# Two attention layers and a routed feed-forward: the order of maximum, residual add, bias add and powers changed on VectorE and GpSimd

## What was changed

On VectorE the first maximum of a pair goes ahead of the residual add. On GpSimd the output-bias add goes from the end of the second pair to the start of the first pair of a block (it now waits for the normalise of block b+2), and the layer norm's power goes behind the second pair's first subtraction. The final layer norm's means and variances are only stored by GpSimd; for the first 60 tiles VectorE works out the inverse deviations once, at the end of attention, by an integer seed and three Newton steps. In the cross layer the biases of q and k are no longer added by a matmul of six bf16 rows; ScalarE adds them while copying from PSUM, in two copies each, for even and odd columns.

```diff
             def project(t, src, signal, into=front_ps):
                 out = into[:, :, :].rearrange("p t c -> p (t c)")
                 att, i = t // 2, t % 2
-                if att:
-                    pe.matmul(out, bt[:, 4 * att + i, :], rows[:, :], start=True, stop=False)
                 pe.matmul(out, w_in[:, att, i, :], src[:, :, :].rearrange("d t c -> d (t c)"),
-                          start=(att == 0), stop=True).then_inc(signal, 1)
+                          start=True, stop=True).then_inc(signal, 1)
...
             def evacuate_k(b, att):
...
-                    act.activation(k_sb[:, :], src, ACT.Copy).then_inc(s_ke, 1)
+                    if isinstance(b, int) and b == BLOCKS:
+                        act.wait_ge(s_xcol, 3)
+                    for odd in range(2):
+                        ins = act.activation(k_sb[:, :].rearrange("p (c o) -> p c o", o=2)[:, :, odd],
+                                             src.rearrange("p (c o) -> p c o", o=2)[:, :, odd],
+                                             ACT.Identity, bias=x_col[:, odd, 1:2])
+                    ins.then_inc(s_ke, 1)
...
             def evacuate_q(b, par, att, src=front_ps):
...
-                    act.activation(q_sb[par][:, :, :], src[:, :, :], ACT.Copy, scale=HD ** -0.5).then_inc(s_qe, 1)
+                    for odd in range(2):
+                        ins = act.activation(q_sb[par][:, :, :].rearrange("p t (c o) -> p t c o", o=2)[:, :, :, odd],
+                                             src[:, :, :].rearrange("p t (c o) -> p t c o", o=2)[:, :, :, odd],
+                                             ACT.Identity, bias=xq_col[:, odd:odd + 1], scale=HD ** -0.5)
+                    ins.then_inc(s_qe, 1)
...
             def cross_tables():
...
-                dve.wait_ge(s_tab, 1)
+                dve.wait_ge(s_tab, 2)
+                dve.tensor_copy(x_col[:, 0, :], b_col[:, 3:5]).then_inc(s_xcol, 1)
+                dve.tensor_tensor(x_col[:, 1, :], b_col[:, 3:5], sym_col[:, :], ALU.add).then_inc(s_xcol, 1)
+                dve.wait_ge(s_xcol, 2)
+                dve.tensor_scalar(xq_col[:, :], x_col[:, :, 0], HD ** -0.5, None, ALU.mult).then_inc(s_xcol, 1)
...
                     add_bias(n, h, 0, b, par, att)
                     if h == 0 and far is not None:
                         normalise(b + 2, par, far)
+                    maximum(n, h, 0)
                     if not (first and u < 2):
                         residual(n - 2, b - 1, att)
-                    maximum(n, h, 0)
                     add_bias(n, h, 1, b, par, att)
                     maximum(n, h, 1)
...
             residual(n - 2, 2 * BLOCKS - 1, 1)
...
+            dve.wait_ge(s_mean3, BLOCKS - 1)
+            link(dve.tensor_scalar(ve3[:, :], stat3[:, 0:EARLY, 1], EPS, None, ALU.add))
+            link(dve.tensor_scalar(half3[:, :], ve3[:, :].bitcast(I32), 1, None, ALU.logical_shift_right))
+            link(dve.tensor_scalar(y3[0][:, :], half3[:, :], -1.0, float(0x5f3759df), ALU.mult, ALU.add))
+            for i in range(3):
+                y = y3[i % 2][:, :].bitcast(F32)
+                last = rstd3[:, 0:EARLY] if i == 2 else y3[1 - i % 2][:, :].bitcast(F32)
+                link(dve.scalar_tensor_tensor(out=y3a[:, :], in0=y, scalar=-0.5, in1=y, op0=ALU.mult, op1=ALU.mult))
+                link(dve.tensor_tensor(y3b[:, :], y3a[:, :], ve3[:, :], ALU.mult))
+                link(dve.scalar_tensor_tensor(out=last, in0=y3b[:, :], scalar=1.5, in1=y, op0=ALU.add, op1=ALU.mult))
             normalise_out(n - 1)
             residual(n - 1, 2 * BLOCKS - 1, 1)
...
-            def final_deviation(j):
+            def keep_final(j):
                 pool.wait_ge(s_stat3, j + 1)
-                after(pool, s_rstd3, j)
                 passed(pool, s_passed_g)
-                pool.tensor_tensor(mean3[:, bass.ds(j * BLOCK, BLOCK)], mv3[:, :, 0], nil[:, :],
+                pool.tensor_tensor(stat3[:, bass.ds(j * BLOCK, BLOCK), :], mv3[:, :, :], nil[:, :, :],
                                    ALU.add).then_inc(s_mean3, 1)
-                pool.tensor_scalar(vareps3[:, :], mv3[:, :, 1], EPS, 1.0, ALU.add, ALU.mult).then_inc(s_veps3, 1)
-                pool.wait_ge(s_veps3, j + 1)
-                pool.tensor_tensor(rstd3[:, bass.ds(j * BLOCK, BLOCK)], vareps3[:, :], mhalf[:, :],
-                                   ALU.pow).then_inc(s_rstd3, 1)
...
                     near, next_stats = att_of(b + 1, att), att_of(b + 3, att)
+                    if h == 0 and near is not None:
+                        if att_of(b + 2, att) is not None:
+                            pool.wait_ge(s_ln, b + 3)
+                        add_out_bias(b + 1, near)
                     if h == 1 and near is not None:
                         spread_k(b + 1, 1 - par)
+                    subtract_max(n, h, 0)
                     if h == 1 and next_stats is not None:
                         inverse_deviation(b + 3, 1 - par)
-                    subtract_max(n, h, 0)
                     if h == 0 and near:
                         mask_bias(b + 1, 1 - par)
                     if h == 1 and att == 1 and not (static and b < BLOCKS + 2):
-                        final_deviation(b - BLOCKS - 2)
+                        keep_final(b - BLOCKS - 2)
                     subtract_max(n, h, 1)
-                    if h == 1 and near is not None:
-                        add_out_bias(b + 1, near)
```

More of the change, by code:

```diff
@@ L120, in build @@
         empty = sb("empty", [P, REC])
-        mean3 = sb("mean3", [P, TILES])
+        stat3 = sb("stat3", [P, TILES, 2])
+        mean3 = stat3[:, :, 0]
         rstd3 = sb("rstd3", [P, TILES])
-        attention(nc, a, x_all, cst, w1, w2, s_we, empty, mean3, rstd3)
+        attention(nc, a, x_all, cst, w1, w2, s_we, empty, stat3, rstd3)
         sh = dict(experts_of=sb("experts_of", [P, ROUTED // ROUND], I32), w1=w1, w2=w2, mean3=mean3, rstd3=rstd3)
@@ L126, in build, with attention @@
         experts(nc, a, cst, sh)
-def attention(nc, a, x_all, cst, w1, w2, s_we, empty, mean3, rstd3):
+def attention(nc, a, x_all, cst, w1, w2, s_we, empty, stat3, rstd3):
     ctx = ExitStack()
@@ L144, in attention @@
         b_out = sb("b_out", [P, 2, D])
-        b_col = sb("b_col", [P, 3])
+        b_col = sb("b_col", [P, 5])
+        sym_col = sb("sym_col", [P, 2])
+        x_col = sb("x_col", [P, 2, 2])
+        xq_col = sb("xq_col", [P, 2])
         q_bias = sb("q_bias", [P, 1])
@@ L172, in attention @@
         mhalf = sb("mhalf", [P, BLOCK])
-        nil = sb("nil", [P, BLOCK])
+        nil = sb("nil", [P, BLOCK, 2])
+        EARLY = (BLOCKS - 1) * BLOCK
+        ve3 = sb("ve3", [P, EARLY])
+        half3 = sb("half3", [P, EARLY], I32)
+        y3 = [sb(f"y3{i}", [P, EARLY], I32) for i in range(2)]
+        y3a = sb("y3a", [P, EARLY])
+        y3b = sb("y3b", [P, EARLY])
         rstd = [sb(f"rstd{i}", [P, BLOCK]) for i in range(2)]
@@ L176, in attention @@
         mv3 = sb("mv3", [P, BLOCK, 2])
-        vareps3 = sb("vareps3", [P, BLOCK])
         xn = sb("xn", [P, BLOCK, D])
@@ L254, in attention @@
         s_bcol = sem("s_bcol")
+        s_xcol = sem("s_xcol")
         s_bin = sem("s_bin")
@@ L264, in attention @@
         s_mean3 = sem("s_mean3")
-        s_veps3 = sem("s_veps3")
-        s_rstd3 = sem("s_rstd3")
+        s_newton = sem("s_newton")
         s_passed_p = sem("s_passed_p")
@@ L376, in project_symmetry @@
                     mm = pe.matmul(out_ps[0:8, 0:D], sym_at[:, i, :], w_sym[:, i, :], start=(i == 0), stop=(i == 2))
+                for i in range(2):
+                    mm = pe.matmul(out_ps[:, 3 * P + i:3 * P + i + 1], w_sym[:, i, :], sym_in[:, :], start=True, stop=True)
                 mm.then_inc(s_symps, 1)
@@ L463, in values @@
                     if isinstance(n, int) and n == 0:
-                        pe.wait_ge(s_tab, 1)
+                        pe.wait_ge(s_tab, 2)
                         pe.wait_ge(s_fold, 1)
@@ L738, in final_stats @@
                 dve.wait_ge(s_bn3, BLOCK * (j + 1))
-                after(dve, s_veps3, j)
                 after(dve, s_mean3, j)
@@ L766, in _ @@
             fold_value_bias()
+            dve.tensor_copy(sym_col[:, :], out_ps[:, 3 * P:3 * P + 2]).then_inc(s_tab, 1)
             dve.tensor_copy(tab[:, 1, :], out_ps[0:8, 0:D]).then_inc(s_tab, 1)
@@ L797, in _, with link @@
             residual(n - 2, 2 * BLOCKS - 1, 1)
+            done = [0]
+            def link(ins):
+                done[0] += 1
+                ins.then_inc(s_newton, 1)
+                dve.wait_ge(s_newton, done[0])
+            dve.wait_ge(s_mean3, BLOCKS - 1)
[8 more added lines that the diff above has]
+                link(dve.scalar_tensor_tensor(out=last, in0=y3b[:, :], scalar=1.5, in1=y, op0=ALU.add, op1=ALU.mult))
             normalise_out(n - 1)
@@ L804, in _ @@
             pool.memset(mhalf[:, :], -0.5).then_inc(s_mhalf, 1)
-            pool.memset(nil[:, :], 0.0).then_inc(s_mhalf, 1)
```

(9 more changed lines are left out.)

## The computation

```python
# x, ctx: (128, 64, 128) f32, 16 heads of 8
x = x + self_attention(layernorm(x))          # scores/sqrt(8), causal, decay -(i - j)
x = x + cross_attention(kv=ctx, q=layernorm(x), mask)
#   q, k, v = cat(input, (pos % 2) * Wsym) @ W + b   -> W[0:128] part, plus a row that odd positions add
#   logits = (q k' + bias(distance, parity)) / sqrt(8); softmax; @ Wo + bo
x = x + moe(layernorm(x))                     # 8 experts, capacity 1024 tokens each, gelu
```

## The kernel as it stood

| | before |
|---|---|
| median of 3 runs | 904.45 us |
| the profiled execution's own time | 904.66 us |
| its span | 902.7 us |
| TensorE busy | 624.6 us (69%) |
| VectorE busy | 673.6 us (75%) |
| ScalarE busy | 504.5 us (56%) |
| GpSimd busy | 581.3 us (64%) |

### One profiled run, no edit

How to read it: one execution, slowest core, us unless ns; L and a number is a source line. 1 busy time by engine, 2 the same in 40 slices (tenths; PEclk the granted TensorE clock), 3 DMA queues, 4 the chain that set the end, 5 groups by cost and what they waited for, 6 DMA issues and landing times. The chain is left out here.

```text
span 902.7 us, 34400 instructions
## 1 busy us (share of the span) xinstructions
PE 624.6 (69%) x13129; PEld 463.0 (51%) x13129; DVE 673.6 (75%) x1760; ACT 504.5 (56%) x1017; POOL 581.3 (64%) x578
## 2 busy tenths in 40 slices
PE   7769898988988888888878888778102000079991
PEld 3557666666666666566656666533001000068881
DVE  6768989989997889888888887676996422256761
ACT  4547777777776666666766677536000234255650
POOL 5838788787886778878888788600000577637775
PEclk9989999999999999999999999879555555579996
DMA  8960000000001000000000030000000222245550
GB/s 237 319 164 6 0 0 0 0 0 0 0 2 27 16 18 16 14 25 15 13 13 24 14 95 2 3 1 0 0 0 0 75 102 104 94 122 159 162 146 23
DMA packets 50487, 45.41 MB, mean 50 GB/s; under 512 B 13209, under 2 KB 45411, under 8 KB 50428
## 3 DMA queue, kind: packets, MB, share of 16 engines
q1 hardware_dynamic: 45052, 31.94, 13.1%
q0 software_dynamic: 5376, 12.66, 4.0%
HBM read 22.41 MB, written 22.68 MB: 50 GB/s over the span
## 5 line engine op out<-in xcount | busy, mean ns | idle before, releaser
L861 POOL TENSOR_TENSOR logit<-logit,top 128x1024 f32<-128x1024 f32 x128 | 243.0, 1902 | 115.5 <-DVE top L718 115.3
L601 ACT ACTIVATE probT<-probT_ps 128x512 f32<-128x512 f32 x256 | 139.3, 595 | 80.0 <-PE probT_ps L455 79.2
L455 PE MATMUL probT_ps<-cst,logit 128*128 128x128 f32 x1024 | 141.0, 282 | 41.3 <-ACT logit L596 40.2
L596 ACT ACTIVATE logit<-logit 128x1024 f32<-128x1024 f32 x128 | 135.9, 1062 | 47.6 <-POOL logit L861 46.3
L718 DVE TENSOR_REDUCE top<-logit 128x16 f32<-128x1024 f32 x128 | 155.7, 1217 | 2.2
L455 PEld LDWEIGHTS probT_ps<-cst,logit 128*128 128x128 f32 x1024 | 112.4, 142 | 77.3 <-issue 62.3
L1061 POOL DMA_INDIRECT slots<-record,slot_of x64 | 61.7, 964 | 128.6 <-DVE record L1347 109.3
L468 PEld LDWEIGHTS out_ps<-v_bd,probT 128*32 128x32 f32 x8192 | 83.6, 111 | 59.2 <-issue 43.2
L468 PE MATMUL out_ps<-v_bd,probT 128*32 128x18 f32 x8192 | 96.8, 187 | 17.2 <-issue 8.3
L1441 POOL DMA_INDIRECT out<-res,token x72 | 71.3, 990 | 38.0 <-DVE res L1544 20.0
L1457 PE MATMUL f_xT_ps<-cst,f_record 128*128 128x128 f32 x72 | 21.7, 302 | 102.9 <-DMA f_record<-slots 102.5
(11 more groups left out here) (197 smaller groups left out, 1191.3 us busy)
## 6 DMA issues: line engine op xcount, KB each, us to landing
slots<-empty SPq DMA_DIRECT2D x1, 9288.0 KB, 38.0
f_record<-slots SPq DMA_DIRECT2D x72, 129.0 KB
ctx_in<-in_ctx SPq DMA_DIRECT2D x16, 256.0 KB, 2.8
w<-in_L_ffn_W SPq DMA_DIRECT2D x16, 128.0 KB, 2.5
out<-res,token POOLq DMA_INDIRECT x72
slots<-record,slot_of POOLq DMA_INDIRECT x64, 2.6
cst<-in_cst SPq DMA_DIRECT2D x1, 924.0 KB, 7.5
x_all<-in_x SPq DMA_DIRECT2D x2, 256.0 KB, 3.7
```

The costliest lines, as they stand in the source:

```text
L455: mm = pe.transpose(probT_ps[:, m, :], logit[2 * w + t][:, 2 * m:2 * m + 2, :], ident)
L596: act.activation(logit[2 * w + t][:, :, :], logit[2 * w + t][:, :, :], ACT.Exp).then_inc(s_prob, 1)
L601: act.activation(probT[t][:, 4 * half:4 * half + 4, :], probT_ps[:, 4 * half:4 * half + 4, :], ACT.Copy).then_inc(s_pTe, 1)
L861: pool.tensor_tensor(logit[2 * w + t][:, :, :], logit[2 * w + t][:, :, :], top[2 * w + t][:, :].unsqueeze(2).to_broadcast([P, HEADS, SEQ]) ...
```

## Expected

It took VectorE to set the pace in attention, TensorE just behind, with at most 53 us of wait to win: 60%, 32 us, less 1 us for the tail, gives 904.5 - 31 = 873 us, range 859 to 890.

## Timing with the edit

Change in run time: -4.1%.

The changed kernel takes 868.44 us (median of 4 runs, 867.03 to 871.41) against 904.24 us for the kernel before in the same session: ratio 0.9593, 95% interval 0.9567 to 0.9619, so it is 4.1% faster. The profiled execution has a span of 866.2 us against 902.7 us, 36.5 us less.

A forecast was written before the change was run, and what follows sets the result against it.

The forecast's parts named there:

- The ring of in-order queues: In attention: maximum, subtraction, exponential, transposes, projection, residual, next maximum wait in a circle; the residual add waits 53.4 us in total.
- VectorE's work stays, so at most 53 us can go.: In attention, VectorE's busy time was taken as unchanged, so only the residual add's wait, at most 53 us, could go.
- lie beside the path: New ScalarE copies per cross block and tiny steps at start and tail: off the path, or costing 1 to 3 us once.
- I take 60%, 32 us: Share of VectorE's 53 us wait in attention taken as gained; part of the rest returns as other waits.
- the forecast of 31 us: Whole gain forecast: 32 us of the residual add's wait, less 1 us for the tail.
- VectorE sets the pace and TensorE is just behind it.: In attention, VectorE and TensorE busy 163.57 and 164.11 of 190 us (self), 168.78 and 161.79 (cross).
- exposes some 0.2 us: Before an even pair's first subtraction, GpSimd's 1.41 us bias add runs beside the 1.21 us maximum, exposing some 0.2 us.
- The forecast's way to a slower end: Residual still waits; bias add's whole 1.41 us precedes a subtraction in 32 blocks; a third of 45 us seen, 919 us; slower 0.04.

## Review

### Why the prediction was right, and where it was not

The forecast was 873 us in a range of 859 to 890, and faster with a chance of 0.91; 868.44 us was measured, 4.6 us below the forecast. The direction and the size held. Not every step did. The main cause of the gain is the order of two instructions on VectorE: with the first maximum of each pair ahead of the residual add, and nothing else changed, the kernel took 888.04 us, 18.8 of the 36.8 us less.

- **The ring of in-order queues was the main cause. Right.** The forecast said that the first maximum of a pair paid for VectorE's wait for the output projection two pairs back, and that this projection stood behind transposes that hang on the maximum before. Moving only the maximum ahead of the residual add took the kernel from 905.97 to 888.04 us (18.8 us by the ratio), and the wait before the residual add fell from 47.4 to 8.4 us over 40 to 556 us. With only this put back in the changed kernel it took 883.85 us, 14.5 us more, the largest loss of any part.
- **"VectorE's work stays, so at most 53 us can go." Wrong.** The normalises, VectorE's instructions for the layer norm, took 71.0 us before and 36.2 us after, and VectorE's whole busy time fell from 673.6 to 648.0 us. In the kernel before, 39 of the 128 normalises were held: they ran into an instruction of GpSimd and ended only 146 to 154 ns after it, up to 1475 ns against a median of 344. In 27 this was the output-bias add, in 12 the subtraction of the maximum. The change makes the bias add wait for the normalise, and in its timing no subtraction meets one either. The timeline that the forecast read showed the hold: four normalises from 173.47 to 175.61 us, the bias add from 173.53 for 1.41 us; it was read as work. The bias add moved alone gained nothing (906.58 us), as the residual add behind the normalises waited 27 us longer instead, 19.6 of them for TensorE and 8.2 for the bias add itself. With the maximum first as well the kernel took 876.52 us, 11.2 us less than with the maximum alone. With only the wait dropped from the changed kernel, so that the bias add may run beside the normalises again, it took 881.92 us, 10.6 us more.
- **The new operations "lie beside the path". Right, but what the change takes away was left out of the sum.** The new steps for the last layer norm's deviations were twelve, not nine or so; they took 2.9 us where VectorE then still waited 1.3 us for TensorE. The forecast named what left TensorE and GpSimd and gave it no term in its sum. With the q and k bias matmuls put back alone in place of ScalarE's split copies the changed kernel took 876.79 us, 8.0 us more. With the final powers back on GpSimd alone it took 874.25 us, 6.0 us more. With the layer norm's power back ahead of the subtraction it took 873.05 us, 5.5 us more. These three are rough: their intervals reach from 5 to 11, 3 to 9 and 2 to 9 us.
- **Of the 53 us of wait, "I take 60%, 32 us". The total came near, but this term did not.** Over the whole run VectorE's wait for the projection before the residual add fell from 56.2 to 14.0 us. The one before the reciprocal of the sums rose from 12.2 to 34.8 us and the one for the scores from 5.0 to 13.0 us, so of 42.2 us won 22.6 + 8.0 us came back. VectorE's whole idle time fell by only 10.9 us; the other 25.6 us of the 36.5 us are busy time that went, which the forecast had at nothing. Part by part, the maximum moved alone gave 18.8 us, the undisturbed normalise behind it 11.2 us and the three remaining parts on top of these two 36.8 - 30.0 = 6.8 us. That the forecast of 31 us lies so near is luck in good part: the wait was taken to give more than it did, and the held normalises and the bias matmuls were left out.
- **"VectorE sets the pace and TensorE is just behind it." Not by the figures it cites.** In the self layer TensorE was the busier, 164.11 against 163.57 us. After the change TensorE is busier in both layers.
- **GpSimd's bias add "exposes some 0.2 us". Right.** The first subtraction of the pair starts 0.18 to 0.44 us (median 0.32) after its maximum, 0.08 us before. The forecast's way to a slower end, the bias add's whole 1.41 us on the path, did not come about.

The parts do not add up. Undone one at a time from the changed kernel they cost 14.5 + 8.2 + 8.0 + 5.5 + 6.0 = 42.2 us, against 36.8 us for all. The three small parts (matmuls, power, final powers) with the bias add gave 22.3 us while the residual add still stood ahead of the maximum, and the same three gave 6.8 us on top of maximum and bias add. A reading that fits is that everything inside the ring counts while it sets the pace, and that TensorE's queue sets it more once the ring is open (busy 172.88 of 190 us in the cross layer); as VectorE is busy 171.33 us there, the runs do not settle which of the two it is.

The Trainium skill, page "SBUF — State Buffer", section "Who interferes with whom", says that a VectorE instruction with two SBUF inputs contends with a GpSimd instruction that reads SBUF, that the pair of ports they share is locked for a whole instruction, and that the other one blocks in full. The traces agree: the normalise reads x and the deviations from SBUF, the longest took 1475 - 344 = 1131 ns more than the median beside a bias add, and all 39 that were held ended 146 to 154 ns after the bias add (1261 to 1416 ns) or the subtraction (1.90 us) that ran beside them. The maximum, with one SBUF input, ran beside GpSimd's work as well and was never stretched: 1205 to 1223 ns over all 128.

Two things stay open. One is why the power behind the subtraction is worth more in the cross layer than in the self layer; the runs show where, not through which wait. The other is what the final powers cost by: with them back, normalises in the cross layer were held again for 5.9 us, but a like hold there (5.0 us) cost only some 1 us when the bias add was put back.

### What to carry to other kernels

When an engine waits for a result that comes from its own earlier output, look at what stands behind the wait in its queue, and put what feeds the ring ahead of it; here that one swap of two instructions was half the gain. Compare the longest duration of an instruction with its median before taking its busy time as work, and look at what GpSimd does at that moment. A part that is worth nothing alone can be worth 11 us behind another one, so test parts both alone and undone.

### What the runs showed of the hardware

An f32 VectorE scalar_tensor_tensor of 128x128 with two inputs in SBUF takes 344 ns; when a GpSimd add of 128x512 (1.27 us) in SBUF had started 0.2 us earlier, four in a row took 2.02 us instead of 1.13 us. Each normalise over 500 ns, in every run that had one (152 in eight kernels), ended 145 to 154 ns after the GpSimd add or subtraction that ran beside it. GpSimd's add is stretched far less: 1264 to 1290 ns in the changed kernel, up to 1416 ns in the kernel before (median 1322), where it started while a normalise ran. The inverse square root of 60 columns by a seed and three Newton steps took twelve VectorE instructions of 0.18 to 0.22 us, 2.9 us in all, against 1.02 us of GpSimd power per block of four columns.
